# A new order for VectorE's slot in the router stage, for the weight loads, and for attention's first split

**Trace summary.** How to read it: one execution, slowest core, us unless ns; L and a number is a source line. 1 busy time by engine, 2 the same in 40 slices (tenths; PEclk the granted TensorE clock), 3 DMA queues, 4 the chain that set the end, 5 groups by cost and what they waited for, 6 DMA issues and landing times.

```text
span 1950.4 us, 45343 instructions
## 1 busy us (share of the span) xinstructions
PE 1852.8 (95%) x14357; PEld 1326.0 (68%) x14372; DVE 1260.7 (65%) x2452; ACT 999.8 (51%) x3199; POOL 1059.4 (54%) x1178
## 2 busy tenths in 40 slices
PE   5777799999999998999999999999999999999997
PEld 4666455554555557777777778777777777877774
DVE  6989333223111116778888878778778788787874
ACT  5778232111111114666666666666666666665664
POOL 2212323232232214776777777777777777776775
PEclk9999899999999999999999999999999999999997
DMA  8886599999999981221221212222222122121120
GB/s 318 303 316 253 180 401 405 401 406 393 394 405 401 404 321 32 88 71 60 86 67 57 91 59 65 81 70 65 66 79 70 59 86 70 57 89 59 65 66 28
DMA packets 113132, 340.60 MB, mean 175 GB/s; under 512 B 14016, under 2 KB 14016, under 8 KB 96576
## 3 DMA queue, kind: packets, MB, share of 16 engines
q1 hardware_dynamic: 74176, 239.37, 32.4%
q0 software_dynamic: 20480, 67.13, 10.6%
q10 hardware_dynamic: 18432, 33.56, 4.5%
HBM read 256.12 MB, written 83.89 MB: 174 GB/s over the span
## 4 chain that ended last, share of the span: by engine, by line
PE 35%; POOL 28%; issue 26%; DVE 5%; ACT 2%; DMA 1%; POOLq 1%; SPq 0%; DVEq 0%; ACTq 0%
PE score_ps L674 22%; POOL probs L477 15%; PE bank L695 6%; POOL rows L503 6%; POOL v_change L488 3%; PE score_ps L665 3%; POOL pT_prev L482 3%; PE bank L767 1%; DMA x<-in_L_attn_x 1%; PE score_ps L735 1%; PE bank L757 1%; ACT junk_z L879 1%; DVE bn L1037 1%; POOLq L39 1%; POOL slot_now L501 1%
## 5 line engine op out<-in xcount | busy, mean ns | idle before, releaser
L986 ACT ACTIVATE probs<-merged,nmx 128x128 f32<-128x128 f32 x1024 | 399.2, 391 | 166.3 <-DVE nmx L1316 164.5
L674 PE MATMUL score_ps<-wexp,xT 128*128 128x512 f32 x1024 | 461.6, 594 | 1.5 <-DVE xT L1214 1.5
L482 POOL TENSOR_TENSOR pT_prev<-pT_all,keep_prev 128x512 f32<-128x512 f32 x256 | 299.2, 1169 | 227.6 <-ACT pT_all L965 223.7
L477 POOL TENSOR_TENSOR probs<-probs,rsum 128x512 f32<-128x512 f32 x256 | 341.0, 1332 | 40.7 <-DVE rsum L1325 40.7
L1214 DVE COPY xT<-score_ps 128x512 f32<-128x512 f32 x128 | 88.4, 691 | 382.0 <-PE score_ps L665 381.8
L674 PEld LDWEIGHTS score_ps<-wexp,xT 128*128 128x128 f32 x1024 | 186.6, 192 | 186.4 <-issue 186.4
L695 PE MATMUL bank<-xT_hi,wqkv_hi 128*128 128x256 f32 x1024 | 302.5, 295 | 6.7 <-DVE xT_lo L1294 6.1
L695 PE MATMUL bank<-xT_lo,wqkv_hi 128*128 128x256 f32 x1024 | 292.4, 286 | 0.0
L695 PE MATMUL bank<-xT_hi,wqkv_lo 128*128 128x256 f32 x1024 | 291.6, 285 | 0.0
L903 ACT ACTIVATE ysb<-score_ps 128x512 f32<-128x512 f32 x128 | 76.4, 597 | 416.5 <-PE score_ps L674 416.5
L965 ACT ACTIVATE pT_all<-bank 128x512 f32<-128x512 f32 x256 | 153.2, 598 | 236.9 <-PE bank L767 236.4
(11 more groups left out here) (158 smaller groups left out, 3196.7 us busy)
## 6 DMA issues: line engine op xcount, KB each, us to landing
wexp<-in_L_ffn_we SPq DMA_DIRECT2D x128, 1024.0 KB, 7.8
yb_rows<-ysb ACTq DMA_DIRECT2D x128, 256.0 KB, 7.6
x<-in_L_attn_x SPq DMA_DIRECT2D x64, 256.0 KB, 4.7
xT_tiles<-ysb SPq DMA_DIRECT2D x64, 256.0 KB, 3.9
xT<-xT_tiles SPq DMA_DIRECT2D x32, 512.0 KB, 4.4
acc<-in_L_attn_x SPq DMA_DIRECT2D x64, 256.0 KB, 4.8
out<-acc SPq DMA_DIRECT2D x64, 256.0 KB, 2.0
xa_rows<-rows SPq DMA_DIRECT2D x32, 256.0 KB, 4.2
```

The lines of the kernel that those rows point to most:

```text
L477: gp.tensor_tensor(part, part, rsum[:, s % 2, :].unsqueeze(2).to_broadcast([P, 4, P]), ALU.mult).then_inc(probs_scaled, 1)
L482: gp.tensor_tensor(pT_prev[:, s % 2, :], pT_all[:, s % 2, :], keep_prev[:, :], ALU.mult).then_inc(pT_made, 1)
L674: ins = mm(y_ps[b % 2][:, :], rowsT[:, b % 2, k, :], wexp[:, b, k, :], start=(k == 0), stop=(k == KT - 1))
L986: ins = sc.activation(probs[:, s % 2, hh * P:(hh + 1) * P], merged[:, s % 2, hh * P:(hh + 1) * P], ACT.Exp, bias=nmx[:, s % 2, hh:hh + 1], ...
```

**Old kernel.**

| what | value |
|---|---|
| measured | 1952.1 us median (1951.68 to 1953.51) |
| profiled execution | 1952.2 us, its span 1950.4 us |
| busy over the span | PE 95%, DVE 65%, ACT 51%, POOL 54% |
| first stage, about 15 to 218 us | DVE slot 12.1 us: onehot at 74.80, 86.91 and 99.02 us |
| raw_qkv load issued in it | onehot at 99.62 and 125.23 us: that body 25.6 us, others 24.2 us |
| counts on POOL, mean | pairs_sum 1153 ns, group_sum 679 ns, before 710 ns |
| DVE L1054, L1062, L1069 in the opening (14.66 to 15.50 us) | 0.17, 0.17, 0.16 us |
| expert stage, about 221 to 723 us | 3.9 us an expert; PE 60.00 of 60 us busy, DMA 400 GB/s at 240 to 300 us |
| attention | from 726 us to the end |

**Reference program.**

```python
xn = layernorm(x)                                  # x: 4 x 2048 x 512, f32
# attention layer: RMS norm, 16 heads of 32, causal band of 128 keys
a = rmsnorm(xn) * g
q, k, v = split(a @ Wqkv, 3)
h = xn + softmax(mask(q @ k_ext.T * scale)) @ v_ext @ Wo
# expert layer: 128 experts, each 512 x 512, at most 128 tokens each
logits = xn @ wg
e1, e2 = best and second best expert of each token
loc1, loc2 = running position of the token in its expert (cumulative counts)
buf[e1*128 + loc1] += xn * (loc1 < 128);  buf[e2*128 + loc2] += xn * (loc2 < 128)
yb = einsum("ecd,edf->ecf", buf, we)
y = g1 * v1 * yb[idx1] + g2 * v2 * yb[idx2]
out = x + h + y
```

**Change tried.** VectorE's slot gets a new order: the masks come before the last two statistics, position reads and placing stand among the refining of the root, and the factors come last. ScalarE takes the root after the fourth tile instead of the third. On TensorE the positions stand before the logits of the third tile. SyncE issues one expert load after each of bodies 1 to 4 instead of two after bodies 0 and 1, and the raw weights in pieces after bodies 3, 4 and 5, wo after 6; its loops over bodies are written out. The loads of attention's first tiles go ahead of the last four expert loads, and ScalarE's rounding and VectorE's taking off of the first pair stand before the last body of experts.

```diff
--- before.py
+++ after.py
@@ -320,20 +320,20 @@
 
                             load_x(n + 2 * TB, h, j)
 
-            norm_body(0)
-            load_expert(0, 0)
-            load_expert(1, 1)
-            norm_body(1)
-            load_expert(2, 2)
-            load_expert(3, 3)
-            with sp.Fori(2, NG // 2) as i:
+            def load_raw(k):
+                sp.dma_start(raw_qkv[:, k, :], wqkv.rearrange("(p k) n -> p k n", k=KT)[:, k, :]).then_inc(raw_in, 16)
+
+            for i in range(NG):
                 norm_body(i)
-            sp.dma_start(raw_qkv[:, :, :], wqkv.rearrange("(p k) n -> p k n", k=KT)).then_inc(raw_in, 16)
-            with sp.Fori(NG // 2, NG - 2) as i:
-                norm_body(i)
-            sp.dma_start(raw_wo[:, :, :], wo.rearrange("(k p) n -> p k n", p=P)).then_inc(raw_wo_in, 16)
-            norm_body(NG - 2)
-            norm_body(NG - 1)
+                if 1 <= i <= EB:
+                    load_expert(i - 1, i - 1)
+                if i in (3, 4):
+                    load_raw(i - 3)
+                if i == 5:
+                    load_raw(2)
+                    load_raw(3)
+                if i == 6:
+                    sp.dma_start(raw_wo[:, :, :], wo.rearrange("(k p) n -> p k n", p=P)).then_inc(raw_wo_in, 16)
             for j in range(TB):
                 store_xT(NT - TB + j, j)
 
@@ -344,9 +344,8 @@
                     wait(sp, y_done, n + 1)
                     load_expert(n + EB, b)
 
-            with sp.Fori(0, NE - 1) as i:
+            with sp.Fori(0, NE - 2) as i:
                 expert_loads(i)
-
             routed(sp)
 
             def load_xT3(pair, h):
@@ -363,6 +362,7 @@
             load_xT3(0, 0)
             load_xT3(1, 1)
             load_acc(0, 0)
+            expert_loads(NE - 2)
             def pair_body(i, h):
                 pair = i * 2 + h
                 last = is_last(i, NB)
@@ -604,8 +604,11 @@
                 transposes(g, h, 0)
                 for j in range(1, TB):
                     transposes(g, h, j)
+                    if j == TB - 1:
+                        between(j)
                     logits(g, h, j - 1)
-                    between(j)
+                    if j < TB - 1:
+                        between(j)
                 logits(g, h, TB - 1)
 
             def positions(i, h):
@@ -851,11 +854,10 @@
                     sc.activation(xTa[j], t_ps[j % 2][:, :], ACT.Copy).then_inc(xT_made, 1)
                     if not (is_last(i, NG) and h == 1):
                         norms(i, h + 1, j)
-                    if j == 2:
-                        if not (is_first(i) and h == 0):
-                            sums(*group_back(i, h))
-                        if not is_last(i, NG):
-                            root_of(g + 2, h)
+                    if j == 2 and not (is_first(i) and h == 0):
+                        sums(*group_back(i, h))
+                    if j == 3 and not is_last(i, NG):
+                        root_of(g + 2, h)
                 if not (is_first(i) and h == 0):
                     put_ids(*group_back(i, h))
                 keep_logits(g, h)
@@ -909,7 +911,7 @@
                 if c < KT:
                     raw, hi = raw_qkv[:, c, :], wqkv_hi[:, c, :]
                     if c == 0:
-                        act.wait_ge(raw_in, 16)
+                        act.wait_ge(raw_in, 16 * KT)
                         act.wait_ge(gvec_scaled, 1)
                     sc.activation(raw[:, 0:D], raw[:, 0:D], ACT.Identity, scale=gvec_q[:, c:c + 1]).then_inc(raw_scaled, 1)
                     sc.activation(raw[:, D:3 * D], raw[:, D:3 * D], ACT.Identity, scale=gvec[:, c:c + 1]).then_inc(raw_scaled, 1)
@@ -927,8 +929,6 @@
                 round_weights(c)
             with act.Fori(KT + 2, NE - 1) as i:
                 expert_body(i)
-            expert_body(NE - 1)
-
 
             def read_unit(unit, u, pair):
                 kind, a, c = unit
@@ -988,8 +988,10 @@
                                         accum_out=psum_row[:, s % 2, hh:hh + 1])
                 ins.then_inc(probs_made, 1)
 
+            routed(act)
             for a in range(2):
                 round_xT(a, 0, 0)
+            expert_body(NE - 1)
             h_now[0] = 1
             for u, unit in enumerate(PROJECTION):
                 if u in (FIRST_V, FIRST_V + 1):
@@ -1149,28 +1151,31 @@
                         best_two(bi, bh, route)
                     if ahead:
                         statistics(i + 1, h, 0, stats)
-                        statistics(i + 1, h, 1, stats)
                     if ranked:
                         best_experts(bh, route)
                     if ahead:
+                        statistics(i + 1, h, 1, stats)
+                    if ranked:
+                        choices(bi, bh, route)
+                        masks(bi, bh, route)
+                    if ahead:
                         statistics(i + 1, h, 2, stats)
                         statistics(i + 1, h, 3, stats)
-                    if ranked:
-                        choices(bi, bh, route)
-                    if ahead:
                         aggregates(h, stats)
                         variances(h, stats)
                     if ranked:
-                        masks(bi, bh, route)
+                        own_positions(bi, bh)
                     if ahead:
                         refine_square(g + 2, h, stats)
+                    if ranked:
+                        place(bi, bh, 0)
+                    if ahead:
                         refine_product(h, stats)
+                    if ranked:
+                        place(bi, bh, 1)
+                    if ahead:
                         refine_root(h, stats)
                         factors(g + 2, h, stats)
-                    if ranked:
-                        own_positions(bi, bh)
-                        place(bi, bh, 0)
-                        place(bi, bh, 1)
 
             repeated(dve, NG, norm_body)
             route = Chain(dve, route_step, (NB - 1) * ROUTE)
```

**Predicted.** VectorE was taken to bound the kernel where the change acts first (23.06 of 25 us busy), with ScalarE's turn as the new limit. Slots 19 + loads 3 + attention's start 0 = 22 us less: 1930 us, range 1923 to 1941.

**After the run.** Faster: a run takes 1.3% less time than it did.

The changed kernel took 1926.8 us (median of four runs, 1926.4 to 1930.3) beside 1952.6 us; ratio 0.9871, 95% interval 0.9858 to 0.9883. Its profiled execution took 1926.7 us, span 1925.0 us. The forecast was 1930 us, range 1923 to 1941.

What follows compares the result with a forecast made beforehand.

Steps and rivals of the forecast that it cites:

- Slots: First stage, one slot per group of 512 tokens: 10.7 us expected, 1.4 less, over 14 slots: 19 us gained.
- ScalarE's ring: First stage: factors, norms, transposes, logits, kept logits; if it closes later than VectorE's slot, each slot takes 12.4 us.
- Loads: First stage: spreading them removes VectorE's waits for x; 3 us gained after some is paid again in the middle bodies.
- Attention's start: Gap before attention, 723.0 to 726.2 us, should mostly move one body earlier; gain 0, at most 1 us.
- ScalarE's turn: First stage, the new limit: root only after the fourth tile, norms wait for factors; some 9.2 us of work per slot.
- The way to a slower kernel: 14 slots at 12.4 us behind ScalarE's ring, loads before last experts costing TensorE 3 us: 1959 us; slower 0.03.

**Why the prediction was right.**

**Main cause.** In each slot of the first stage three operations of VectorE on 128x8 or 128x4 elements had taken 0.74, 0.52 and 0.60 us instead of 0.15 to 0.17, because they began while GpSimd's counts (1.15, 0.68, 0.68 us) were in progress, and each ended 0.02 to 0.03 us after the count that it met. Holding the counts back in the kernel before, with VectorE's order untouched, cut a plain slot from 12.11 to 10.84 us and the time from 1953.4 to 1942.4 us. Holding them back in the changed kernel, so that they fell on the factors, brought a slot from 10.58 to 11.51 us and the time from 1926.8 to 1940.6 us. So 1.27 us of the 1.58 us that an average slot lost is the end of that collision. The remaining 0.3 us is a balance of small terms, by the times from start to start: about 1.2 us are gone (ScalarE's root, waited for 0.52 to 0.59 us before and now under the position reads, and the short gaps around the variances and the steps of refining), and about 0.9 to 1.0 us came in (0.4 us before the masks, 0.2 us before the aggregates, 0.13 us at one variance, and 0.42 us of issue time at the start of every second slot).

The Trainium skill, "SBUF — State Buffer", section "Who interferes with whom", says that VectorE and GpSimd share a pair of ports as an exclusive lock, taken by a VectorE operation in a 2-port mode, or by one with two SBUF inputs against a GpSimd operation that reads SBUF, and that the later one is blocked until the first ends. The ends above, 0.02 to 0.03 us behind the count's, agree with it; the operation of 0.60 us has one tensor input, so the rule fits it only if it ran in a 2-port mode, which no trace here shows. It also says that a tensor_reduce never contends on this chip; the position reads, 1.27 us for two while a count ran beside them, agree, though they read PSUM and so test it weakly.

**Slots, forecast 19 us, measured 20.6.** The forecast took 10.7 us for the new slot, 1.4 us less over 14 slots (19.6 us, put down as 19), with ScalarE's ring (factors, norms, transposes, logits, kept logits) as the new limit. There were 13 slots, of 10.53 us on average, and VectorE did not wait for the ring: it stood 0.30 us in each slot for its own copy before the masks and 0.42 us for issue in every second one. The logits that it ranked at 76.35 us had been kept by ScalarE since 75.20 us. The ring was near, though. With VectorE's new order alone (1940.8 us), ScalarE waited for the variances and VectorE 0.5 us for the logits in each slot of 10.89 us; taking the root after the fourth tile and the positions before the third tile's logits, together, removed that. So the slot's gain was right in cause and 0.2 us too careful, and the new limit was named wrongly: it is VectorE's own order, not ScalarE's turn.

**Loads, forecast 3 us, measured 5.4 to 6.8.** This is the mis-sized term. The forecast was that spreading the weight loads ends VectorE's waits for x, and that the middle bodies, with an expert matrix and raw weights together near 400 GB/s, would pay some of it back. They paid nothing: no statistic waited for x after the opening, at 397 GB/s. In these traces one body's extra load stays within the two groups by which x is loaded ahead; two matrices at once do not. And the price of the old places was higher in every kernel with shorter slots: 5.4 us of long slots in the kernel before (slots of 12.1 us), 6.3 us with the old loads in the changed kernel (10.6 us; 1933.6 us in place of 1926.8), 6.3 us with VectorE's new order alone (10.9 us), 10.3 us when the counts alone were moved (10.8 us). Slot length alone does not set it, as the last two show; what does was not separated. Spreading is thus part of what lets the shorter slot be cashed in.

**Attention's start, forecast 0, measured 0.** The argument was that the stop only moves. It did: TensorE's gap of 3.1 us before attention became one of 4.07 us before the product of the first expert of the last body, since VectorE must wait for ScalarE's rounding, behind ScalarE's copy of the last product, before it may copy the next expert's rows. With the old start put back in the changed kernel the time was 1926.7 us. Two terms were missing from the argument: after the new stop the next product took 6.58 us and not 3.44, and in return attention itself ran 4.4 us shorter (1219.9 beside 1224.2 us), 2.4 us of it in one stretch of 24 products that was at the lower clock before. Both recur: in all three traces with the new start that product took 6.55 to 6.58 us and the stretch 3.08 us, while the stretch took 5.46 us in three of the four traces with the old start. The forecast knew nothing of either, so that they cancel to 0.4 us is luck.

**The way to a slower kernel** was that the ring closes later than VectorE's slot (slots of 12.4 us) and that the loads ahead of the last experts cost TensorE 3 us. Neither came true: slots were 10.53 us, and TensorE's only wait over 1 us in the last experts, 4.07 us, was for VectorE's copy and not for an expert's matrix.

Where the two profiled executions differ by 25.4 us, 26.0 come from the 13 slots, -1.0 from opening and tail of the stage, 0.4 from all that follows.

**What to carry to other kernels.**

Lay the timelines of VectorE and GpSimd side by side and compare end times: a tiny operation that takes several times its usual length and ends with the other engine's operation is a collision, and it is cured by giving the other engine's work a neighbour that is not hurt (here statistics), without making anything smaller. When a stage gets shorter, look again at the transfers that it had absorbed: the same bursts cost 5.4 us at 12.1 us a slot and 6.3 to 10.3 us in three kernels with slots of 10.6 to 10.9. Moving work ahead of a loop's last body gained nothing here, because the engines that must do it also feed the next step; the stop moved with it.

**What the runs showed of the hardware that was not expected.**

Ranking and statistics don't mind the counts: with the counts laid under them, two statistics took 1.27 us, four MAX8 0.87 us and a FIND_INDEX8 0.29 us, as without.

TensorE's clock doesn't follow from the length of a stop alone. TensorE stood 2.94 and 2.93 us before the same 24 products in the two kernels; the granted clock was then 0.53 from 750 to 756 us in the kernel before, and the products took 5.46 us, while in the changed kernel it was 1.00 from 729 to 735 us and they took 3.08 us. The window of the kernel before, then that of the changed kernel:

```profile
750.00:756.00 6.00, 6.00 (x32) 5.55 (x32) 2.94 (x6) 2.05 (x10) 4.25 (x5) 0.53 0.25 72
729.00:735.00 6.00, 4.85 (x56) 3.93 (x58) 5.20 (x11) 3.03 (x11) 4.74 (x6) 1.00 0.25 66
```

After the 4.07 us stop in the changed kernel it was 0.56, which is mostly the lower level of 1.2 GHz:

```profile
683.00:687.00 4.00, 0.26 (x3) 0.07 (x1) 1.62 (x3) 1.57 (x3) 0.00 (x0) 0.92 1.02 424
687.00:694.00 7.00, 6.67 (x11) 2.94 (x12) 0.88 (x2) 0.05 (x1) 0.00 (x0) 0.56 0.97 395
694.00:705.00 11.00, 11.00 (x33) 5.27 (x32) 1.39 (x2) 1.74 (x3) 0.00 (x0) 1.00 0.21 82
```

It isn't chance from run to run alone: the 24 products took 3.08 us in all three traces with attention's new start, and 5.46 us in three of four with the old one. What decides it between two stops of one length, these runs leave open. It is worth 2.4 us there and 3.1 us at the slow product, not much under the 4 to 5 us by which a kernel's runs differ here.
